# Column norms of phi: from ScalarE squares of a slot-major copy to GpSimd squares and TensorE sums of the channel-major copy

## The chip, the cores and the metric

The kernel runs on the eight cores of one Trainium2 chip, each core with two of the sixteen sequences and with no traffic between cores. The metric is the device time of one execution in microseconds, that of the slowest core. The engines of a core are TensorE (PE; its weight loads are listed apart as PEld), VectorE (DVE), ScalarE (ACT), GpSimd (POOL) and the queue that issues DMAs (SyncE, SP).

## The reference

One layer: token, position and type embeddings with a layer norm; an attention that inverts a 64x64 landmark kernel by iteration (12 heads, 6 iterations); and a soft mixture of 32 experts with 32 slots each. The part around the change is the routing of the mixture, where `phi` holds one column of 192 channels for each of 1024 slots and every column is divided by its norm:

```python
def _l2norm(v, axis):
    n = jnp.sqrt(jnp.sum(v * v, axis=axis, keepdims=True))
    return v / jnp.maximum(n, EPS)
xn = _l2norm(x, axis=2)
phin = scale * _l2norm(phi, axis=0)
logits = jnp.einsum('bld,des->bles', xn, phin)
d_w = jax.nn.softmax(logits, axis=-1)
c_w = jax.nn.softmax(logits.reshape(b, l, E * S), axis=-1)
slots = jnp.einsum('bld,bles->besd', xn, d_w)
h = jax.nn.gelu(jnp.einsum('besd,edh->besh', slots, w1) + b1[:, None, :], approximate=False)
eo = jnp.einsum('besh,ehd->besd', h, w2) + b2[:, None, :]
return jnp.einsum('bkd,blk->bld', eo.reshape(b, E * S, d), c_w)
```

The norms of `phi` depend on no token. They are needed when the logits are computed, after the attention.

## The kernel before

Every engine has its own program, written out by hand in the order in which it runs, and engines wait for each other by semaphores; there is no scheduler. In what follows 0 and 1 are the two sequences of a core.

SyncE issues the loads in this order: ids, constants (`rows`), and after the first gathered tokens the projection weights `wT`, then `phT` (`phi` slot-major: 128 slots on partitions, 8 chunks of 192 channels), then `phn` (`phi` channel-major: 96 channels on partitions, two halves, 1024 slots), `pT`, and the weights of the first three expert pairs (L303 to L324).

The front of the kernel, up to the first iteration, runs so. GpSimd gathers the tokens; VectorE embeds and normalises them. TensorE transposes the normed rows (L1097), ScalarE copies them to SBUF as `xT` (`copy_rowsT`, L509), TensorE computes queries and keys (`queries_keys`, L1106) and values (L1120), ScalarE copies these out (L513, L514, L518). From the keys GpSimd makes landmarks (L404, L406), from the queries VectorE makes a block-diagonal `qbd` (L753 to L756), and TensorE computes the scores of the landmarks (`scores`, L1115). VectorE takes maxima (`bank_max(0)`, L765, L766), ScalarE exponentials (`exp32_direct(0)`, L540, L543), VectorE scales the landmark kernel (`kernel2(0)`, L791, L794) and then does maxima and differences of sequence 1 (`max2(1)` to `diff3(1)`). TensorE transposes the results (`transpose_k2`, L1153; `transpose_k3`, L1159), ScalarE copies them, TensorE squares (`square_k2`, L1172), spreads a scale (`spread_scale`, L1177), multiplies by the values (`kernel3_v`, L1181), and with VectorE's `first_X` and `first_w` the first Newton step can start: `square(0, 0, c)`, L1193. That step also waits for two halves of a block-diagonal copy `gbd`, the upper from ScalarE (`state_bd`, L561), the lower from GpSimd (`state_bd`, L446). Six Newton iterations with L1193 and L1201 follow, then the projection, the routing and sixteen expert pairs (L1368, L1385), the end (L1401).

The norms of `phi` run beside this front. ScalarE squares `phT` in place and sums each chunk along the channels (`sum_phi`, L524): four chunks between `copy_rowsT(0)` and `copy_rowsT(1)`, four between `copy_values(0)` and `copy_qk(1)`. GpSimd, behind the landmarks of sequence 1, guards the sums against zero (L410), raises them to -1/2 (L413), multiplies by the scale (L415) and repeats each along 96 elements (L419, `phb`). TensorE transposes `phb` in two groups of four (`spread_phi`, L1139), which puts the factors of 512 slots on 96 partitions; ScalarE copies each group to `phrow` (L581); GpSimd multiplies `phn` by it in four products of 96x512 (`unit_columns`, L438). `unit_columns(0)` stands ahead of GpSimd's `state_bd(0, 0, c)`, behind six memsets and the four products of the block-diagonal landmarks `kbd` (L423 to L430). `keep_warm` are matmuls of the identity whose results nobody reads (L1088).

The order of the calls on ScalarE around the change is this:

```python
copy_rowsT(0)
sum_phi(range(0, 4))
copy_rowsT(1)
copy_qk(0)
copy_values(0)
sum_phi(range(4, ES // P))
copy_qk(1)
copy_values(1)
```

Of the kernel before, what the change touches and what calls it, by code (L numbers as in the profile page):

```python
# [7 lines left out]
ALU = mybir.AluOpType  # L8
ACT = mybir.ActivationFunctionType
AX = mybir.AxisListType  # L10

P = 128
CORES = 8
LN_EPS = 1e-5
NORM_EPS2 = 1e-24
# [3 lines left out]
KD = 96  # L19


def build(nc, ids_d, tok_w, rows_d, w_qkvT, w_projT, phi, phiT, w1, b1, w2, b2, out):
    S, B = ids_d.shape[0], ids_d.shape[1] // 2
    C = tok_w.shape[1]
# [23 lines left out]
    with ExitStack() as ctx:  # L48
# [32 lines left out]
        wT = one("wT", [KD, NK, 3, 2 * P])  # L81
        phT = one("phT", [P, ES // P, C])
        phs = one("phs", [P, ES // P])
        phr = one("phr", [P, ES // P])
        phb = one("phb", [P, ES // P, KD])
        phrow = one("phrow", [KD, ES])

# [81 lines left out]
        def sems(text):  # L169
            return [ctx.enter_context(nc.semaphore(n)) for n in text.split()]  # L170

        def sem_list(name, n):
            return [ctx.enter_context(nc.semaphore(f"{name}{k}")) for k in range(n)]

        ids_in, consts_in, qkv_weights_in, out_weights_in, phi_in, phiT_in, b2_in = sems("ids_in consts_in qkv_weights_in out_weights_in phi_in phiT_in b2_in")

# [4 lines left out]
        (identity_ready, masks_ready, memsets_done, pads_ready, blocks_zeroed, type_rows_ready, type_added,  # L181
         phi_summed, phi_guarded, phi_rooted, phi_scaled, phi_rows, phi_spread_psum, phi_spread, phi_ready) = sems(
            "identity_ready masks_ready memsets_done pads_ready blocks_zeroed type_rows_ready type_added "
            "phi_summed phi_guarded phi_rooted phi_scaled phi_rows phi_spread_psum phi_spread phi_ready")
        (a_embedded, a_embedding_normed,
# [116 lines left out]
        def _(sp):  # L302
# [4 lines left out]
            sp.dma_start(wT[:, :, :, 0:C], w_qkvT).then_inc(qkv_weights_in, 16)  # L307
            sp.dma_start(phT[:, :, :], phiT).then_inc(phiT_in, 16)
            sp.dma_start(phn[:, :, :], phi).then_inc(phi_in, 16)
# [55 lines left out]
        def _(pool):  # L365
# [42 lines left out]

            pool.wait_ge(phi_summed, ES // P)
            pool.tensor_scalar(phs[:, :], phs[:, :], NORM_EPS2, 0.0, ALU.max, ALU.add).then_inc(phi_guarded, 1)  # L410
            pool.wait_ge(phi_guarded, 1)
# [94 lines left out]
        def _(act):  # L506
# [12 lines left out]

            def sum_phi(chunks):  # L520

                act.wait_ge(phiT_in, 16)
                for c in chunks:
                    act.activation(phT[:, c, :], phT[:, c, :], ACT.Square, accum_out=phs[:, c:c + 1]).then_inc(phi_summed, 1)  # L524

            copy_rowsT(0)
            sum_phi(range(0, 4))
            copy_rowsT(1)
            copy_qk(0)
            copy_values(0)  # L530
            sum_phi(range(4, ES // P))
            copy_qk(1)
# [12 lines left out]
            def copy_k2T(l):  # L545
                act.wait_ge(a_kernel2T_psum, now(l))
                for c in range(2):
                    act.activation(k2T[l][:, pairs(c), :], bank[l][c][:, 0:3 * (P + 1)].rearrange("p (q n) -> p q n", q=3), ACT.Copy).then_inc(a_kernel2T, 1)
# [29 lines left out]
            def spread_phi(c):  # L578

                act.wait_ge(phi_spread_psum, c + 1)  # L580
                act.activation(phrow[:, 512 * c:512 * c + 512], bank[1][0][0:KD, :], ACT.Copy).then_inc(phi_spread, 1)  # L581
# [3 lines left out]
            exp32_direct(0)  # L585
            spread_phi(0)
            act.wait_ge(a_diff2, 1)
            act.activation(e2[1][:, :, :], e2[1][:, :, :], ACT.Exp).then_inc(a_exp2, 1)
            copy_k2T(0)
            copy_k3T(0)  # L590
            spread_phi(1)
            act.wait_ge(a_diff3, 1)
            act.activation(e3[1][:, :, :], e3[1][:, :, :], ACT.Exp).then_inc(a_exp3, 1)
            copy_k2T(1)
            for c in range(2):
# [85 lines left out]
        def _(dve):  # L681
# [79 lines left out]
            def bank_max(l):  # L761

                dve.wait_ge(a_scores32_psum, now(l))
                for a in range(NP // 2):
                    dve.tensor_reduce(nm2[l][:, 2 * a:2 * a + 2], s32(l)[:, a, :, P:P + M], AX.X, ALU.max, negate=True)  # L765
                    dve.tensor_reduce(nm3[l][:, 2 * a:2 * a + 2], s32(l)[:, a, :, 0:P], AX.X, ALU.max, negate=True).then_inc(a_bank_max, 1)  # L766
# [316 lines left out]
        def _(pe):  # L1083
# [46 lines left out]
            values(1)  # L1130
            scores(1)
            def spread_phi(c):

                pe.wait_ge(phi_rows, 1)
                pe.wait_ge(a_values, 2)
                if c > 0:
                    pe.wait_ge(phi_spread, c)
                for j in range(4):
                    last = pe.transpose(bank[1][0][0:KD, P * j:P * j + P], phb[:, 4 * c + j, :], ident[:, 0:P])  # L1139
                last.then_inc(phi_spread_psum, 1)  # L1140

            spread_phi(0)
            keep_warm(WARM1, bank[0][0])

# [95 lines left out]
            transpose_k3(0)  # L1240
            spread_phi(1)
            transpose_column_sums(0)
            square_k2(0)
            pe.wait_ge(phi_spread, 2)
            spread_scale(0)
# [216 lines left out]
```

## Time and profile before

| | us |
|---|---|
| time, median of 3 runs | 201.11 (199.44 to 203.78) |
| span of the profiled execution, slowest of 8 cores (core 4) | 199.1 |
| spans of the eight cores in it | 194.9 to 199.1 |
| busy in core 4: TensorE, VectorE, ScalarE, GpSimd | 178.0, 153.9, 77.9, 41.9 |

Of the profiled execution the span is recorded, from the first to the last instruction of a core, and not the time of the whole execution; the median of the runs lies 2.0 us above this span. A fp32 matmul stands in the profile as two records of TensorE and two weight loads. The granted clock of TensorE is given as a share of its full 2.4 GHz. A row of the timeline gives start, duration, engine, line, operation, tiles and shapes, and in brackets the idle time of the engine before it and what ended that; rows of neighbouring like instructions are merged, with their count behind the x.

### The profile page before, as it was taken

The numbers are of one execution on the slowest core, as the hardware profiler recorded it, in microseconds if no ns is written. First come the engines' busy times: TensorE is split into PE (matmuls) and PEld (weight loads), VectorE is DVE, ScalarE is ACT, GpSimd is POOL, SyncE is SP. The second block draws the span as 40 slices with busy tenths as digits, with TensorE's granted clock in tenths as the row PEclk, the third lists the DMA queues.
The fourth block names the chain that finished last, engine by engine and source line by source line (L and its number), as shares of the span: only waits on it lengthen the run. The fifth ranks groups of instructions, "written<-read, shape, count | busy, mean of one in ns | idle before, by whom it ended". The sixth has DMA issues, their size and how long they took to land.

```text
span 199.1 us, 4239 instructions; the slowest of 8 cores (194.9 to 199.1 us)
## 1 busy us (share of the span) xinstructions
PE 178.0 (89%) x1572; PEld 131.5 (66%) x1572; DVE 153.9 (77%) x423; ACT 77.9 (39%) x217; POOL 41.9 (21%) x78
## 2 busy tenths in 40 slices
PE   4946997899999999989899996597599999999994
PEld 4945997788999999954242462472584747474782
DVE  5685359957797995767899899999999867676824
ACT  2006266265687887012375530121104141414122
POOL 5551399355122222016004300000000000000000
PEclk9998599999999999999999999589799999999999
DMA  4499999989998900000019999999999999996001
GB/s 61 128 253 242 239 356 288 268 204 283 360 260 240 246 35 2 0 8 0 0 14 307 279 296 286 390 246 241 408 248 228 383 282 233 340 370 224 7 3 40
DMA packets 7621, 41.30 MB, mean 207 GB/s; under 512 B 1088, under 2 KB 2080, under 8 KB 5456
## 3 DMA queue, kind: packets, MB, share of 16 engines
q1 hardware_dynamic: 7504, 40.83, 71.0%
q8 instruction: 13, 0.21, 0.5%
q0 software_dynamic: 96, 0.20, 0.3%
q14 instruction: 8, 0.07, 0.1%
HBM read 40.82 MB, written 0.20 MB: 206 GB/s over the span
## 4 chain that ended last, share of the span: by engine, by line
PE 79%; DMA 7%; DVE 5%; issue 4%; ACT 3%; SPq 0%
PE ps L1368 21%; PE ps L1385 18%; PE ps L1201 8%; PE ps L1193 8%; DMA phT<-phiT_dram 5%; PE ps L1326 3%; PE ps L1338 3%; PE ps L1401 3%; DMA h<-tok_w_dram,ids 2%; PE ps L1106 2%; PE ps L1115 2%; PE ps L1181 2%; PE ps L1236 1%; PE ps L1210 1%; DVE k L794 1%
## 5 line engine op out<-in xcount | busy, mean ns | idle before, releaser
L1036 DVE STREAM_TRANSPOSE hT<-hg 64x192 f32<-64x192 f32 x128 | 47.7, 373 | 7.0 <-ACT hg L648 4.8
L1368 PE MATMUL ps<-w1t,xs 65*32 65x384 f32 (+1 forms) x512 | 43.1, 486 | 0.8 <-ACT xs L639 0.8
L1385 PE MATMUL ps<-w2t,hT 128*64 128x192 f32 x384 | 36.9, 354 | 7.1 <-issue 7.1
L1385 PEld LDWEIGHTS ps<-w2t,hT 128*64 128x64 f32 x384 | 30.7, 149 | 15.2 <-issue 11.8
L1368 PEld LDWEIGHTS ps<-w1t,xs 65*32 65x32 f32 (+1 forms) x512 | 16.3, 109 | 25.2 <-issue 21.4
L648 ACT ACTIVATE hg<-ps 128x384 f32<-128x384 f32 x32 | 15.4, 490 | 27.0 <-PE ps L1368 16.6
L670 ACT ACTIVATE eo<-ps 32x192 f32<-32x192 f32 x32 | 10.3, 322 | 34.7 <-PE ps L1385 27.2
L1201 PE MATMUL ps<-tt,ybd 128*128 128x128 f32 x144 | 17.6, 276 | 0.0
L1193 PE MATMUL ps<-g,gbd 128*128 128x128 f32 x144 | 17.3, 276 | 0.0
L1201 PEld LDWEIGHTS ps<-tt,ybd 128*128 128x128 f32 x144 | 16.8, 192 | 0.7 <-issue 0.7
L1047 DVE COPY eo<-ps 32x192 f32<-32x192 f32 x32 | 11.1, 347 | 7.9 <-PE ps L1385 7.4
L1193 PEld LDWEIGHTS ps<-g,gbd 128*128 128x128 f32 x144 | 16.6, 192 | 0.2 <-issue 0.2
L567 ACT ACTIVATE ybd<-ps 64x192 f32<-64x192 f32 x48 | 15.5, 323 | 2.4 <-PE ps L1193 1.3
L1055 DVE STREAM_TRANSPOSE cwT<-dw 32x256 f32<-32x256 f32 x32 | 13.9, 436 | 0.6
L446 POOL TENSOR_SCALAR gbd<-g 64x192 f32<-64x192 f32 x24 | 8.4, 350 | 26.3 <-DVE g L859 19.2
L1088 PE MATMUL ps<-ident 128*128 128x128 f32 x62 | 10.7, 340 | 2.6 <-DMA ids<-ids_dram 2.6
L1088 PEld LDWEIGHTS ps<-ident 128*128 128x128 f32 x62 | 10.1, 253 | 2.8 <-issue 2.8
L561 ACT ACTIVATE gbd<-g 64x192 f32<-64x192 f32 x24 | 8.2, 361 | 7.8 <-DVE g L859 5.1
L850 DVE SCALAR_TENSOR_TENSOR tt<-g,ps 128x240 f32<-128x240 f32 (+1 forms) x24 | 8.7, 364 | 3.0 <-ACT ybd L567 3.0
L859 DVE SCALAR_TENSOR_TENSOR g<-wf,ps 128x240 f32<-128x240 f32 x20 | 7.7, 402 | 3.3 <-PE ps L1201 3.3
L854 DVE SCALAR_TENSOR_TENSOR wf<-g,ps 128x240 f32<-128x240 f32 (+1 forms) x24 | 8.7, 364 | 0.0
L1401 PE MATMUL ps<-eo,cwT 128*128 128x192 f32 x32 | 7.3, 351 | 0.1
(169 smaller groups left out, 229.4 us busy)
## 6 DMA issues: line engine op xcount, KB each, us to landing
w2t<-w_dram SPq DMA_DIRECT2D x16, 1152.0 KB, 15.0
w1t<-w_dram SPq DMA_DIRECT2D x16, 768.0 KB
w1t<-w_dram SPq DMA_DIRECT2D x16, 384.0 KB
phT<-phiT_dram SPq DMA_DIRECT2D x1, 768.0 KB, 9.0
phn<-phi_dram SPq DMA_DIRECT2D x1, 768.0 KB, 11.7
rows<-rows_dram SPq DMA_DIRECT2D x1, 576.5 KB, 5.3
wT<-w_qkvT_dram SPq DMA_DIRECT2D x1, 432.0 KB, 5.9
w1t<-b_dram SPq DMA_DIRECT2D x16, 6.0 KB
```

What stands on the lines that cost most here:

```text
L567: act.activation(half(ybd[l], q)[:, pairs(c), M * q:M * q + M], half(pA(l, c), q)[:, :, 0:M], ACT.Copy, scale=1.0 / 256).then_inc(a_square ...
L648: act.activation(hg[p % 2][:, e, :], hid(p, e), ACT.Gelu).then_inc(x_gelu, 1)
L670: last = act.activation(eo[q % 2][SL * x:SL * x + SL, b, :], out_quarter(q, x, b), ACT.Copy)
L1036: last = dve.transpose(half(hT[p % 4], f)[:, e, :, side(b, p % 2), :], half(hg[p % 2], b)[:, e, HQ * f:HQ * f + HQ].rearrange("p (c s) -> ...
L1047: last = dve.tensor_copy(eo[q % 2][SL * x:SL * x + SL, b, :], out_quarter(q, x, b))
L1055: last = dve.transpose(cwT[n:n + SL, :, b, SL * r:SL * r + SL], cw[b][SL * r:SL * r + SL, :, :].rearrange("p (q e) s -> p q e s", e=EQ)[:, ...
L1088: mm(where[:, 0:P], ident[:, 0:P], ident[:, 0:P], start=True, stop=True)
L1193: last = mm(pA(l, c)[:, p, :], gbd[l][:, NP // 2 * c + p, :], g[l][:, NP // 2 * c + p, :], start=True, stop=True)
L1201: last = mm(pZ(l, c)[:, p, :], ybd[l][:, NP // 2 * c + p, :], tt[l][:, NP // 2 * c + p, :], start=True, stop=True)
L1368: last = mm(hid(p, e)[n:n + SL, :], xs[k][:, EP * p + e, b, :], w1t[q][0:CHUNKS[k] + k, k, e, HW * t:HW * t + HW], start=(k == 0), stop=(k ...
L1385: last = mm(ps[n:n + R, OUT_BANKS[q % 2], C * r:C * r + C], hT[p % 4][:, e, c, :, :].rearrange("p b s -> p (b s)"), w2t[p % SLOTS][:, e, c ...
L1401: mm(ps[:, SUM_BANKS[b], 0:C], cwT[:, q, b, :], eo[q % 2][:, b, :], start=False, stop=(q == NQ - 1)).then_inc(x_combined_psum, 1)
```

## The change

`phT` and its load are dropped, and with them ScalarE's `sum_phi`. GpSimd squares the channel-major `phn` into a new tile `phq`, four products of 96x512, behind the landmarks of sequence 1. TensorE sums the squares over the channels: for each of 8 chunks of 128 slots and each of 2 halves of the channels a matmul with the squares as weights and a column of ones as the moving operand, 16 matmuls, into one PSUM bank. VectorE takes the guard against zero out of PSUM, between `bank_max(0)` and `kernel2(0)`; GpSimd goes on from there with the power, the scale and the repeat as before. `phrow` now lies in the first half of `phq`. The first `spread_phi` on TensorE moves from ahead of `keep_warm` to behind `transpose_k3(0)`, the second from there to behind `square_k2(0)`; on ScalarE both copies move back as well.

```diff
-            sp.dma_start(phT[:, :, :], phiT).then_inc(phiT_in, 16)
             sp.dma_start(phn[:, :, :], phi).then_inc(phi_in, 16)
...
-            pool.wait_ge(phi_summed, ES // P)
-            pool.tensor_scalar(phs[:, :], phs[:, :], NORM_EPS2, 0.0, ALU.max, ALU.add).then_inc(phi_guarded, 1)
+            pool.wait_ge(phi_in, 16)
+            for k in range(NK):
+                for c in range(2):
+                    n = slice(512 * c, 512 * c + 512)
+                    pool.tensor_tensor(phq[:, k, n], phn[:, k, n], phn[:, k, n], ALU.mult).then_inc(phi_squared, 1)
+
             pool.wait_ge(phi_guarded, 1)
...
-            def sum_phi(chunks):
-
-                act.wait_ge(phiT_in, 16)
-                for c in chunks:
-                    act.activation(phT[:, c, :], phT[:, c, :], ACT.Square, accum_out=phs[:, c:c + 1]).then_inc(phi_summed, 1)
-
             copy_rowsT(0)
-            sum_phi(range(0, 4))
             copy_rowsT(1)
             copy_qk(0)
             copy_values(0)
-            sum_phi(range(4, ES // P))
             copy_qk(1)
...
             exp32_direct(0)
-            spread_phi(0)
             act.wait_ge(a_diff2, 1)
             act.activation(e2[1][:, :, :], e2[1][:, :, :], ACT.Exp).then_inc(a_exp2, 1)
             copy_k2T(0)
             copy_k3T(0)
-            spread_phi(1)
+            spread_phi(0)
             act.wait_ge(a_diff3, 1)
             act.activation(e3[1][:, :, :], e3[1][:, :, :], ACT.Exp).then_inc(a_exp3, 1)
+            spread_phi(1)
...
             bank_max(0)
+            dve.wait_ge(phi_sums_psum, 1)
+            dve.tensor_scalar(phs[:, :], bank[1][0][:, 0:ES // P], NORM_EPS2, None, ALU.max).then_inc(phi_guarded, 1)
             dve.wait_ge(a_exp2, NP)
             kernel2(0)
...
+            def sum_phi():
+
+                pe.wait_ge(phi_squared, 2 * NK)
+                pe.wait_ge(a_values, 2)
+                for c in range(ES // P):
+                    for k in range(NK):
+                        last = mm(bank[1][0][:, c:c + 1], phq[:, k, P * c:P * c + P], ident[0:KD, P:P + 1], start=(k == 0), stop=(k == NK - 1))
+                last.then_inc(phi_sums_psum, 1)
+
...
-            spread_phi(0)
+            sum_phi()
             keep_warm(WARM1, bank[0][0])
...
             transpose_k3(0)
-            spread_phi(1)
+            spread_phi(0)
             transpose_column_sums(0)
             square_k2(0)
+            spread_phi(1)
             pe.wait_ge(phi_spread, 2)
             spread_scale(0)
```

TensorE, from the scores of sequence 1 to `spread_scale(0)` (`kk1`, `qbd1`: operands of these scores; `k20`, `e30`: the landmark kernel and the exponentials of sequence 0; `csb0`: the scale). Before:

```order
L1115 MATMUL ps<-kk1,qbd1 128x192 x5
L1139 MATMUL ps<-ident,phb 96x128 [waits a_values,phi_rows]
L1139 MATMUL ps<-ident,phb 96x128 x3
L1088 MATMUL ps<-ident 128x128 x4
L1153 MATMUL ps<-ident,k20 128x129 [waits a_exp3,a_kernel2_bd]
L1153 MATMUL ps<-ident,k20 128x129 x5
L1159 MATMUL ps<-ident,e30 128x128 [waits a_exp3]
L1159 MATMUL ps<-ident,e30 128x128 x5
L1139 MATMUL ps<-ident,phb 96x128 [waits phi_spread,a_values,phi_rows]
L1139 MATMUL ps<-ident,phb 96x128 x3
L1164 MATMUL ps<-ident,k2T0 6x128 [waits a_kernel2T]
```

The same place of TensorE now:

```order
L1112 MATMUL ps<-kk1,qbd1 128x192 x5
L1135 MATMUL ps<-ident,phq 128x1 [waits a_values,phi_squared]
L1135 MATMUL ps<-ident,phq 128x1 x15
L1085 MATMUL ps<-ident 128x128 x4
L1158 MATMUL ps<-ident,k20 128x129 [waits a_exp3,a_kernel2_bd]
L1158 MATMUL ps<-ident,k20 128x129 x5
L1164 MATMUL ps<-ident,e30 128x128 [waits a_exp3]
L1164 MATMUL ps<-ident,e30 128x128 x5
L1144 MATMUL ps<-ident,phb 96x128 [waits phi_rows]
L1144 MATMUL ps<-ident,phb 96x128 x3
L1169 MATMUL ps<-ident,k2T0 6x128 [waits a_kernel2T]
```

Where the first four transposes of `phb` stood, the sixteen sums now wait for the squares; those transposes took the place of the second four, which moved behind `square_k2(0)`.

VectorE, from the scores' maxima to `kernel2(0)` (`nm20`, `nm30`: maxima of sequence 0; `r20`, `s20`, `k20`, `e20`: its landmark kernel). Before:

```order
L766 TENSOR_REDUCE nm30<-ps 128x2
L765 TENSOR_REDUCE nm20<-ps 128x2
L766 TENSOR_REDUCE nm30<-ps 128x2
L791 RECIPROCAL r20<-s20 128x6 [waits a_exp2]
L794 TENSOR_TENSOR k20<-e20,r20 64x6x64 [waits a_inv_sums2]
```

The same place of VectorE now:

```order
L761 TENSOR_REDUCE nm30<-ps 128x2
L760 TENSOR_REDUCE nm20<-ps 128x2
L761 TENSOR_REDUCE nm30<-ps 128x2
L825 TENSOR_SCALAR phs<-ps 128x8 [waits phi_sums_psum]
L786 RECIPROCAL r20<-s20 128x6 [waits a_exp2]
```

A wait for the sums of TensorE stands between the last maximum and the reciprocal.

GpSimd, from the landmarks of sequence 1 to the repeat of the factors (`phs`, `phr`, `phb`: sums, factors, factors repeated). Before:

```order
L404 TENSOR_TENSOR kl<-kk 128x128 [waits a_keys]
L406 TENSOR_SCALAR kk<-kl 128x2x64 [waits a_key_pairs_summed]
L410 TENSOR_SCALAR phs<-phs 128x8 [waits phi_summed]
L413 TENSOR_TENSOR phr<-phs,expo 128x8 [waits consts_in,phi_guarded]
L415 TENSOR_SCALAR phr<-phr,rows 128x8 [waits phi_rooted]
L419 TENSOR_SCALAR phb<-phr 128x768 [waits phi_scaled]
```

The same place of GpSimd now:

```order
L403 TENSOR_TENSOR kl<-kk 128x128 [waits a_keys]
L405 TENSOR_SCALAR kk<-kl 128x2x64 [waits a_key_pairs_summed]
L412 TENSOR_TENSOR phq<-phn 96x512 [waits phi_in]
L412 TENSOR_TENSOR phq<-phn 96x512 x3
L416 TENSOR_TENSOR phr<-phs,expo 128x8 [waits consts_in,phi_guarded]
L418 TENSOR_SCALAR phr<-phr,rows 128x8 [waits phi_rooted]
```

Four products took the place of the guard, and the power behind them waits for the guard on VectorE.

## Rows read from the trace of the kernel before

**Rows 1.** Spans and granted clock of two of the cores

```profile
core 4: 199.1 us, clock 0.957
...
core 6: 194.9 us, clock 0.974
```

**Rows 2.** The chain that ended last, core 4: start us, us, what

```profile
7.59 8.99 DMA phT<-phiT_dram
...
16.60 1.49 ACT phT L524 x8
...
18.51 3.65 PE ps L1106 x16
22.16 3.63 PE ps L1115 x12
...
28.62 0.20 DVE r L791
...
40.67 1.58 PE ps L1193 x12
...
82.02 0.57 PE ps L1293 x12
```

**Rows 3.** Timeline of core 4, front of the kernel

```profile
12.82 0.42 PE L1097 MATMUL ps<-ident,xn 128*96 128x128 f32 x2 [2.74 <-DVE xn L725]
...
16.60 0.36 ACT L524 ACTIVATE phT<-phT 128x192 f32<-128x192 f32 x1 [2.95 <-DMA phT<-phiT_dram]
...
18.48 3.39 PEld L1106 LDWEIGHTS ps<-xT,wT 96*128 96x128 f32 x16 [2.08 <-issue]
18.51 3.65 PE L1106 MATMUL ps<-xT,wT 96*128 96x128 f32 x16 [1.81 <-ACT xT L509]
...
23.98 0.35 POOL L406 TENSOR_SCALAR kk<-kl 128x128 f32<-128x128 f32 x1
...
28.67 1.06 PE L1088 MATMUL ps<-ident 128*128 128x128 f32 x8
...
39.12 0.78 POOL L446 TENSOR_SCALAR gbd<-g 64x192 f32<-64x192 f32 x2 [3.16 <-DVE g L816]
```

**Rows 4.** Timeline of core 6, front of the kernel

```profile
18.36 2.22 PE L1115 MATMUL ps<-kk,qbd 128*128 128x192 f32 x12
...
20.73 0.27 POOL L410 TENSOR_SCALAR phs<-phs 128x8 f32<-128x8 f32 x1
...
21.07 2.12 PE L1115 MATMUL ps<-kk,qbd 128*128 128x192 f32 x12
...
23.40 0.19 DVE L791 RECIPROCAL r<-s 128x6 f32<-128x6 f32 x1 [1.11 <-ACT e L540]
...
29.49 2.79 POOL L438 TENSOR_TENSOR phn<-phn,phrow 96x512 f32<-96x512 f32 x2
29.73 2.96 DVE L794 TENSOR_TENSOR k<-e,r 64x384 f32<-64x384 f32 x2
...
35.61 1.58 PE L1193 MATMUL ps<-g,gbd 128*128 128x128 f32 x12
```

**Rows 5.** DMA issues of core 4: KB each, us from issue to landing

```profile
phn<-phi_dram SPq DMA_DIRECT2D x1, 768.0 KB, 11.7
```

**Rows 6.** Groups by line and form, core 4, 9 to 45: busy us, mean ns

```profile
L438 POOL TENSOR_TENSOR phn<-phn,phrow 96x512 f32<-96x512 f32 x4 | 5.0, 1280 | 0.1
...
L1181 PE MATMUL ps<-v,k3T 128*128 128x80 f32 x22 | 2.9, 281 | 0.0
...
L419 POOL TENSOR_SCALAR phb<-phr 128x768 f32<-128x768 f32 x1 | 0.8, 831 | 0.1
```

**Rows 7.** Windows of core 4: busy PE, PEld, DVE, ACT, POOL; PEclk; DMA share; GB/s

```profile
18.50:21.00 2.50, 2.49 (x12) 2.50 (x13) 1.58 (x3) 1.99 (x11) 1.01 (x2) 0.52 1.02 305
...
124.00:126.00 2.00, 0.00 (x0) 0.00 (x0) 1.92 (x6) 0.49 (x1) 0.00 (x0) 0.61 0.99 405
126.00:128.00 2.00, 1.40 (x10) 1.22 (x12) 1.91 (x6) 0.49 (x1) 0.00 (x0) 0.50 1.02 413
```

More of the change, by code:

```diff
@@ L19, with build @@
 KD = 96
-def build(nc, ids_d, tok_w, rows_d, w_qkvT, w_projT, phi, phiT, w1, b1, w2, b2, out):
+def build(nc, ids_d, tok_w, rows_d, w_qkvT, w_projT, phi, w1, b1, w2, b2, out):
     S, B = ids_d.shape[0], ids_d.shape[1] // 2
@@ L81, in build @@
         wT = one("wT", [KD, NK, 3, 2 * P])
-        phT = one("phT", [P, ES // P, C])
+        phq = one("phq", [KD, NK, ES])
+        phrow = phq[:, 0, :]
         phs = one("phs", [P, ES // P])
@@ L85, in build @@
         phb = one("phb", [P, ES // P, KD])
-        phrow = one("phrow", [KD, ES])
         hb = two("hb", [P, C])
@@ L173, in sem_list @@
             return [ctx.enter_context(nc.semaphore(f"{name}{k}")) for k in range(n)]
-        ids_in, consts_in, qkv_weights_in, out_weights_in, phi_in, phiT_in, b2_in = sems("ids_in consts_in qkv_weights_in out_weights_in phi_in phiT_in b2_in")
+        ids_in, consts_in, qkv_weights_in, out_weights_in, phi_in, b2_in = sems("ids_in consts_in qkv_weights_in out_weights_in phi_in b2_in")
         a_row_stats, a_row_mean_var = sem_list("a_row_stats", 2), sem_list("a_row_mean_var", 2)
@@ L181, in build @@
         (identity_ready, masks_ready, memsets_done, pads_ready, blocks_zeroed, type_rows_ready, type_added,
-         phi_summed, phi_guarded, phi_rooted, phi_scaled, phi_rows, phi_spread_psum, phi_spread, phi_ready) = sems(
+         phi_squared, phi_sums_psum, phi_guarded, phi_rooted, phi_scaled, phi_rows, phi_spread_psum, phi_spread, phi_ready) = sems(
             "identity_ready masks_ready memsets_done pads_ready blocks_zeroed type_rows_ready type_added "
-            "phi_summed phi_guarded phi_rooted phi_scaled phi_rows phi_spread_psum phi_spread phi_ready")
+            "phi_squared phi_sums_psum phi_guarded phi_rooted phi_scaled phi_rows phi_spread_psum phi_spread phi_ready")
         (a_embedded, a_embedding_normed,
@@ L1131, in _ @@
             scores(1)
+            def sum_phi():
[5 more added lines that the diff above has]
+                last.then_inc(phi_sums_psum, 1)
             def spread_phi(c):
                 pe.wait_ge(phi_rows, 1)
-                pe.wait_ge(a_values, 2)
                 if c > 0:
@@ L1436 @@
     phi = lay(np.asarray(inputs["L0_ffn_phi"]).reshape(C // KD, KD, -1).transpose(1, 0, 2))
-    phiT = lay(np.asarray(inputs["L0_ffn_phi"]).reshape(C, -1, P).transpose(2, 1, 0))
     w_qkvT = lay(np.asarray(inputs["L0_attn_w_qkv"]).T.reshape(C // KD, KD, 3, C).transpose(1, 0, 2, 3))
@@ L1445 @@
     shared = [
-        ("tok_w", inputs["L0_tok_tok_w"]), ("rows", rows), ("w_qkvT", w_qkvT), ("w_projT", w_projT), ("phi", phi), ("phiT", phiT),
+        ("tok_w", inputs["L0_tok_tok_w"]), ("rows", rows), ("w_qkvT", w_qkvT), ("w_projT", w_projT), ("phi", phi),
         ("w1", w1), ("b1", inputs["L0_ffn_b1"]), ("w2", w2), ("b2", inputs["L0_ffn_b2"]),
```

## The prediction

> **What bounds the kernel now.** I read the cores first: the time is that of the slowest of eight, and in the profiled execution core 4 is the slowest, 4.2 us behind core 6 [rows 1]. Then the chain of waits of core 4 from the start: ScalarE waits for `phT` until 16.60, then `xT` of the second sequence is copied, and the two pieces of TensorE that follow, the queries and keys (L1106) and the scores (L1115), take 3.65 and 3.63 us [rows 2]. From 40.67, the first Newton square (L1193), to the end the chain is almost nothing but TensorE: 199.1 - 40.67 = 158.4 us that the change does not touch. So the question is when that square starts. Then the timeline of core 4: ScalarE sat idle 2.95 us for `phT`, TensorE 1.81 us for `xT` behind it (from 16.70 to 18.51), and after that wait sixteen records took 3.65 us [rows 3]. Core 6 got `phT` earlier and hardly waited: its scores began at 18.36, the norms' chain on GpSimd (L410) at 20.73, VectorE's `kernel2(0)` (L791) at 23.40 and the square at 35.61 [rows 4]. Core 4 had its landmarks on GpSimd, behind which the norms stand, done at 24.33, `kernel2(0)` at 28.62 and the square at 40.67 [rows 2, 3]. From `kernel2(0)` to the square both need the same time: 12.05 and 12.2 us. That is the stretch by which I carry a delay through.
>
> **The change, part by part.**
>
> *ScalarE loses the wait for `phT` and eight squares.* Core 4 then runs as core 6 does now: landmarks done on GpSimd and the scores of the first sequence finished by 20.7, where core 4 had 24.3 and 25.8 [rows 2 to 4]. The gain at that place is 3.6 to 5.2 us on core 4 and nothing on core 6. What is late next on core 4 is no longer a transfer: `phn` now stands in the queue where `phT` stood, which landed at 16.6; before, behind `phT`, it took 11.7 us to land [rows 2, 5]. Both are earlier than or close to 20.7, so the squares wait for GpSimd's own order, not for the DMA.
>
> *GpSimd gains four squares and loses one small operation.* The nearest row is its product of the same 96x512 shape, L438, at 1280 ns [rows 6]: 4 x 1.28 = 5.1 us, from 20.75 to 25.85. Nothing hides them; the norms' chain and all that GpSimd has behind it move back by that. The 0.27 us of L410 go [rows 4]. The Trainium skill (GPSIMD Engine Reference, 3.1 Elementwise — side-by-side cycle accounting) gives about 2.6 cycles at 1.2 GHz for an element of a two-input operation, and 4.1 Engine selection in the same page sends elementwise products to VectorE; an estimate from it is 512 x 2.6 / 1.2 = 1.1 us, four of them 4.4, and the sum would end 0.7 us earlier. The row decides.
>
> *TensorE gains the sums.* 16 matmuls, each a 96x128 weight load and one moving column, are 32 records in the profile (one matmul shows as two). No row has one column. Bounds: the shortest records, L1293 with 32-column weights, are 12 in 0.57 us, so 32 x 0.048 = 1.5 us; at the half clock the 128-column records of L1106 are 16 in 3.65 us, so 32 x 0.228 = 7.3 us [rows 2]. Nearest at the full clock is L1181 with 80 moving columns, 2.9 us for 22 records: 32 x 0.132 = 4.2 us [rows 6]. At the half clock the weight loads of L1106 alone took 3.39 for 16, so 32 x 0.212 = 6.8 us [rows 3].
>
> *Which clock?* On core 4 the clock granted fell to half (0.52) after the 1.81 us wait [rows 3, 7]. In the expert stage TensorE ran nothing in 124 to 126 and the clock granted went to 0.61 there and 0.50 behind it [rows 7]; all eight cores fell in that place. In the changed kernel TensorE finishes the second scores near 23.2 (core 6: 21.07 + 2.1) and waits for the squares until 25.85, 2.6 us; then come 32 records with one column each. I hold that the fall to 1.2 GHz comes on nearly every core, during the sums: ten records at 0.132 and 22 at 0.212, 6.0 us, end at 31.85. The Trainium skill (TensorE: Matmul & The Clock Gate, part 1) has it that the throttled state is the default and activity releases it; by that rule a pause followed by so little work is a risk for the sums and for what follows them, and the rows agree.
>
> *VectorE gains a wait ahead of `kernel2(0)`.* The guard of the norms moves from GpSimd to VectorE, because the sums lie in PSUM, and it is written between `bank_max(0)` and `kernel2(0)`. In order behind it stand `kernel2(0)`, `max2(1)`, `diff2(1)`, `max3(1)`, `diff3(1)`, and for these wait TensorE's transposes, ScalarE's exponentials of the second sequence and, through all of it, the square. So the norms, which were beside the attention, are now in its path: `kernel2(0)` starts at 31.85 + 0.2 = 32.05 instead of 28.62 on core 4 (+3.4) and 23.40 on core 6 (+8.65) [rows 2, 4].
>
> *From there to the square.* 12.1 us as before, plus: the warming matmuls (1.06 us [rows 3]) and the twelve transposes behind them at the half clock, some 2 us more of which 1 is beside VectorE; both `spread_phi` and their ScalarE copies now before `spread_scale(0)`, one after the other, some 1 us. On GpSimd, core 6 needs 32.28 - 21.0 = 11.3 us from the end of the guard to the end of the first two products of L438 [rows 4] (norms' root, repeat, six memsets, four products for the landmarks, then L438); here that ends at 43.3. Core 4 had GpSimd waiting 3.16 us ahead of L446 [rows 3], so this slack is used up, but it is not last. The collision of VectorE's L794 with L438 (2.96 us beside 2.79 on core 6 [rows 4]) is neither gained nor lost. Square at 32.05 + 12.1 + 2.0 = 46.2.
>
> *One transfer of 768 KB less* later on: worth nothing, the chain has no DMA after `phT`.
>
> **Sum.** 46.2 - 40.67 = 5.5 us later on core 4; core 6 ends at 46.2 + (194.9 - 35.61) = 205.5, core 4 at 46.2 + 158.4 = 204.6. The slowest core's span goes from 199.1 to about 205, by 5.9 us. What lies around the span is not recorded; the median of the runs, 201.11, is 2.0 above this span, and I carry the 5.9 over to it: 207.0 us. About 2% (4.0 us) is what a measurement of this kernel tells from no change.
>
> **The rivals.**
>
> *A. The clock holds through the sums.* For it: TensorE was idle 2.74 us before 12.82 on core 4 and its clock did not fall [rows 3]. Against: here the pause goes on, in effect, through the sums. Then the sums take 4.2 us, to 30.05, `kernel2(0)` starts at 30.25, and 12.1 + 0.8 later, at 43.1 at most and 42 without any extra, the square: +1.3 to +2.4, so 202.4 to 203.5. No measurable change.
>
> *B. Not slower but faster: the norms stay inside VectorE's own wait.* Place: the new wait on VectorE. It decides by whether the sums are there when the exponentials are. Squares at the pace of GpSimd's one-input row L419 (831 ns for 768 elements [rows 6], 0.55 for 512) end at 22.95, sums at L1293's pace run from 23.2 to 24.7, and `kernel2(0)` starts at 24.9, 3.7 before core 4's 28.62: 197.4. Over 2% faster needs it ahead of about 24.6. Against: both prices are the shortest in the trace, of other shapes.
>
> *C. GpSimd becomes the bound as well.* Squares stretched by VectorE as L794 and L438 stretch each other, the half clock held longer than the transposes, and `gbd` (L446) behind 11.3 us of GpSimd after a guard at 33: 33 + 11.3 + 1.5 of collision + 0.8 = 46.6 for `gbd`, and the second sequence's products behind that. Square near 48.5: 209.3.
>
> **Chances.** Forecast 0.64, A 0.22, B 0.04, C 0.10. Forecast by itself 204 to 209, of which a fifth lies under 205.1. Slower by over 2%: 0.64 x 0.82 + 0.10 + a little of A = 0.64. Faster: 0.03 from B. Within 2%: 0.33. The range goes from 202.0 (A with no extra) to 210.5 (C).
>
> **What would show it.** Right: GpSimd's four squares at 1.25 to 1.3 us from about 20.7; TensorE idle 2 to 3 us before the sums, then 32 records in 5 to 7 us with the granted clock falling to half; VectorE idle some 9 us before the guard; `kernel2(0)` near 32 on all cores, the first square at 45 to 47; everything after it as long as before. The early half clock at 18.5 gone. Wrong: sums in under 4.5 us with the clock at 1.0 (A), VectorE not waiting (B), or GpSimd ending the wait of the first square (C).

## The result, and the profile after

The changed kernel takes 206.98 us in the median of four runs (205.64 to 208.23), the kernel before beside it 201.81 (199.44 to 203.78): a ratio of 1.036, with a 95% interval of 1.029 to 1.042. It is slower: each of its four runs took longer than each of the four before. Timed again on another chip, beside some of the experiments, it took 205.93 us in the median of six runs against 199.34, 1.031 (1.026 to 1.037). The two medians of the first comparison are of all runs, and their quotient is 1.026; the ratios with their intervals, and the times below, leave out runs in which a die ran slower at a lower clock throughout.

The cores of the profiled execution (208.0 us, 1.8 around the span) against [rows 1]; a core's span goes with its clock:

```profile
core 0: 204.2 us, clock 0.941
core 1: 199.2 us, clock 0.974
core 2: 198.9 us, clock 0.974
core 3: 204.3 us, clock 0.942
core 4: 201.9 us, clock 0.949
core 5: 206.2 us, clock 0.942
core 6: 199.5 us, clock 0.974
core 7: 201.9 us, clock 0.958
```

The slowest is now core 5. Its timeline around the change, one fence each for TensorE, GpSimd and VectorE (start us, duration us, what, idle time before and what ended it; L1103 queries and keys, L1112 scores, L412 the squares, L1135 the sums, L825 the guard, L786 and L789 `kernel2`, L1085 warming matmuls, L1158 the transposes, L441 and L449 GpSimd's products with the norms and its `gbd`):

```profile
13.05 0.42 PE L1094 MATMUL ps<-ident,xn 128*96 128x128 f32 x2 [3.55 <-DVE xn L720]
...
14.38 3.17 PE L1103 MATMUL ps<-xT,wT 96*128 96x128 f32 x16
...
22.95 2.12 PE L1112 MATMUL ps<-kk,qbd 128*128 128x192 f32 x12
26.57 6.47 PE L1135 MATMUL ps<-ident,phq 96*128 96x1 f32 x32 [1.51 <-POOL phq L412]
32.91 2.06 PE L1085 MATMUL ps<-ident 128*128 128x128 f32 x8
34.75 2.79 PE L1158 MATMUL ps<-ident,k 128*128 128x129 f32 x12
...
41.24 0.38 PE L1182 MATMUL ps<-ident,csb 6*128 6x6 f32 x2 [0.68 <-ACT phq L576]
```

```profile
22.50 4.02 POOL L412 TENSOR_TENSOR phq<-phn 96x512 f32<-96x512 f32 x4
...
42.03 2.81 POOL L441 TENSOR_TENSOR phn<-phn,phq 96x512 f32<-96x512 f32 x2
44.93 0.78 POOL L449 TENSOR_SCALAR gbd<-g 64x192 f32<-64x192 f32 x2
```

```profile
33.08 0.17 DVE L825 TENSOR_SCALAR phs<-ps 128x8 f32<-128x8 f32 x1 [8.91 <-PE ps L1135]
33.17 0.18 DVE L786 RECIPROCAL r<-s 128x6 f32<-128x6 f32 x1
33.38 1.14 DVE L789 TENSOR_TENSOR k<-e,r 64x384 f32<-64x384 f32 x2
```

The squares, 1.0 us each (4.02 / 4), begin behind the landmarks. TensorE ends the scores at 25.07 and waits 1.51 us for the squares. Then come the sums, 6.47 us, and VectorE, which had waited 8.91 us, does the guard and `kernel2(0)` at 33.17 (before: 28.62 on core 4, 23.40 on core 6 [rows 2, 4]). The windows show TensorE's clock (last columns: PEclk, DMA share, GB/s), first of core 5, then of core 2:

```profile
13.50:17.00 3.50, 3.50 (x19) 3.50 (x19) 3.00 (x9) 0.38 (x1) 0.59 (x1) 0.51 0.98 291
...
27.00:33.00 6.00, 6.00 (x31) 6.00 (x30) 0.00 (x0) 0.00 (x0) 0.00 (x0) 0.51 1.01 335
33.00:37.40 4.40, 4.40 (x22) 4.40 (x22) 4.15 (x8) 0.52 (x1) 3.88 (x8) 0.50 1.01 208
```

```profile
27.00:33.00 6.00, 6.00 (x39) 5.82 (x40) 4.58 (x9) 1.17 (x3) 4.29 (x9) 0.72 1.05 341
```

On core 5 the granted clock is at half (1.2 of 2.4 GHz) from the sums to the end of the transposes. On core 2 it held through the sums and fell at their end; TensorE's timeline there:

```profile
24.48 3.73 PE L1135 MATMUL ps<-ident,phq 96*128 96x1 f32 x32 [1.51 <-POOL phq L412]
28.07 1.79 PE L1085 MATMUL ps<-ident 128*128 128x128 f32 x8
29.75 2.57 PE L1158 MATMUL ps<-ident,k 128*128 128x129 f32 x12
...
40.70 1.58 PE L1198 MATMUL ps<-g,gbd 128*128 128x128 f32 x12 [0.18 <-ACT gbd L556]
```

All eight cores fell: 0, 3, 4 and 5 during the sums (5.88 to 6.47 us), 1, 2, 6 and 7 at their end (3.73 to 3.93 us). The first Newton square begins at 45.7 to 45.8 us on cores 0, 3 and 5, at 43.4 on core 4 and at 40.7 to 42.3 on the others. The chain of core 5 from there (start, duration, what):

```profile
45.75 1.58 PE ps L1198 x12
...
164.45 27.09 DMA w2t<-w_dram
191.89 4.13 PE ps L1391 x48
```

45.75 against 40.67 is 5.1 us, and to the end it is 206.2 - 45.75 = 160.45 us, 2.0 more than on core 4 before: the last but one of the expert weights came late on this core. 5.1 + 2.0 = 7.1 = 206.2 - 199.1.

### The profile page after: what moved, and what is told of

It reads as the page before. It is cut to its first block, busy times and chain, and to the rows that moved or that the text cites. A ratio compares the mean times of both kernels' runs of the same rounds, so it can differ in the third digit from the quotient of the medians.

```text
span 206.2 us, 4290 instructions; the slowest of 8 cores (198.9 to 206.2 us)
## 1 busy us (share of the span) xinstructions
PE 183.9 (89%) x1604; PEld 137.9 (67%) x1604; DVE 154.8 (75%) x424; ACT 75.4 (37%) x201; POOL 45.7 (22%) x81
## 4 chain that ended last, share of the span: by engine, by line
PE 69%; DMA 16%; issue 5%; DVE 4%; POOL 3%; ACT 2%; SPq 0%; POOLq 0%
PE ps L1391 14%; DMA w2t<-w_dram 13%; PE ps L1374 13%; PE ps L1206 8%; PE ps L1198 8%; PE ps L1332 3%; PE ps L1135 3%; PE ps L1344 3%; DMA rows<-rows_dram 3%; PE ps L1103 2%; POOL phq L412 2%; PE ps L1158 2%; PE ps L1085 2%; PE ps L1186 1%; PE ps L1241 1%
## 5 line engine op out<-in xcount | busy, mean ns | idle before, releaser
L1391 PEld LDWEIGHTS ps<-w2t,hT 128*64 128x64 f32 x384 | 31.5, 149 | 16.4 <-issue 13.6
L1374 PEld LDWEIGHTS ps<-w1t,xs 65*32 65x32 f32 (+1 forms) x512 | 16.2, 109 | 25.3 <-issue 21.4
L1085 PE MATMUL ps<-ident 128*128 128x128 f32 x62 | 11.1, 348 | 3.1 <-DMA ids<-ids_dram 3.1
L449 POOL TENSOR_SCALAR gbd<-g 64x192 f32<-64x192 f32 x24 | 8.4, 350 | 22.6 <-DVE g L856 19.2
L1085 PEld LDWEIGHTS ps<-ident 128*128 128x128 f32 x62 | 10.3, 256 | 3.2 <-issue 3.2
L1135 PE MATMUL ps<-ident,phq 96*128 96x1 f32 x32 | 6.5, 336 | 1.5 <-POOL phq L412 1.5
```

The costliest lines, as they stand in the source:

```text
L1085: mm(where[:, 0:P], ident[:, 0:P], ident[:, 0:P], start=True, stop=True)
L1135: last = mm(bank[1][0][:, c:c + 1], phq[:, k, P * c:P * c + P], ident[0:KD, P:P + 1], start=(k == 0), stop=(k == NK - 1))
L1374: last = mm(hid(p, e)[n:n + SL, :], xs[k][:, EP * p + e, b, :], w1t[q][0:CHUNKS[k] + k, k, e, HW * t:HW * t + HW], start=(k == 0), stop=(k ...
L1391: last = mm(ps[n:n + R, OUT_BANKS[q % 2], C * r:C * r + C], hT[p % 4][:, e, c, :, :].rearrange("p b s -> p (b s)"), w2t[p % SLOTS][:, e, c ...
```

## The experiments

The theory: the norms' chain (squares, sums, guard) now lies in the attention's path. The rivals: the price is VectorE's new wait alone; or the fall of the clock alone; or GpSimd, late with what stands behind the squares. The edits are shown shortened. What all kernels share is the first Newton square; from there to the end the cores of these executions took 156.9 to 163.3 us, 158.5 to 159.4 in the mean of each kernel. The table has the sums and the starts of that square from the timelines of all eight cores of each profiled execution. Its fourth column counts the square from the end of the second scores on the same core, which takes out what happened earlier in that execution. Its last column is the span in the mean of the eight cores, with the range over the runs: the time is that of the slowest core, and one late core moves it.

| kernel | sums, us | first square, us | from the second scores' end, us | mean start of the 8 | time, us | mean span, us |
|---|---|---|---|---|---|---|
| before | none | 35.6 to 40.7 | 12.2 to 13.7 | 37.5 | 201.8 median; beside the experiments 199.3 to 199.7 | beside the experiments 196.2 (195.1 to 197.6) |
| after | 3.73 to 6.47 | 40.7 to 45.8 | 17.7 to 21.0 | 43.3 | 207.0 median | 202.4 (201.5 to 203.7) |
| after, again | 3.75 to 6.21 | 42.6 to 45.6 | 17.8 to 21.1 | 44.0 | 205.9 median | 202.5 (201.8 to 203.5) |
| guard later | 3.73 to 5.90 | 41.0 to 45.9 | 17.8 to 21.2 | 43.8 | 206.2, 207.0 | 202.7, 203.1 |
| wide sums, pause filled | 3.84 | 40.9 to 42.6 | 17.7 to 17.9 | 41.6 | 206.0, 204.7 | 201.1, 201.1 |
| wide sums only | 3.84 | 42.3 to 44.6 | 17.8 to 18.2 | 42.9 | 205.6 | 202.2 |
| pause filled only | 3.73 to 5.43 | 41.2 to 45.9 | 17.7 to 19.6 | 43.6 | 206.9 | 202.5 |
| no squares | 3.63 to 4.68 | 39.3 to 42.6 | 16.2 to 17.5 | 40.9 | 202.7 to 205.4 | 199.9 (199.3 to 200.4) |
| no sums | 0.39 | 37.7 to 40.9 | 14.4 to 14.5 | 39.2 | 202.1, 203.9, 206.7 | 198.4 (197.6 to 199.4) |
| squares on ScalarE | 3.74 | 40.0 to 43.5 | 17.0 to 19.4 | 41.6 | 205.1 median | 200.3 (199.7 to 200.6) |
| norms' chain aside | 3.74 | 37.5 to 42.2 | 13.8 to 15.6 | 39.4 | 200.9 median | 197.6 (196.9 to 198.6) |
| before, sums later | none | 35.6 to 38.6 | 12.4 to 13.8 | 37.4 | 199.8, 200.7 | 196.3, 195.9 |

**The guard later on VectorE.**

```
-dve.wait_ge(phi_sums_psum, 1)                 # ahead of kernel2(0)
-dve.tensor_scalar(phs, bank[1][0][:, 0:8], NORM_EPS2, None, ALU.max)
 kernel2(0); max2(1); diff2(1); max3(1); diff3(1)
+dve.wait_ge(phi_sums_psum, 1)
+dve.tensor_scalar(phs, bank[1][0][:, 0:8], NORM_EPS2, None, ALU.max)
```

> The kernel after, with the guard (the maximum with the epsilon, on VectorE) moved from ahead of kernel2(0) to behind diff3(1); nothing else differs. Theory (the sums stand in TensorE's own order, ahead of the transposes that the attention waits for): kernel2(0) on VectorE begins some 8 us earlier, at about 25 us instead of 33.2 on the profiled core, but the first transposes still begin only behind the last sum, so what is gained is only kernel2(0) and the first k scaling beside the sums, 1 to 1.5 us: the time falls from 207.0 to 205.5 to 206 us. Rival (VectorE's wait for the sums is the whole price): nearly all of the added 5 us returns, 201.5 to 203 us.

Measured: 206.2 and 207.0 us, no gain. The timeline of core 5, VectorE and TensorE:

```profile
25.39 2.01 DVE L789 TENSOR_TENSOR k<-e,r 64x384 f32<-64x384 f32 x2
26.45 5.90 PE L1135 MATMUL ps<-ident,phq 96*128 96x1 f32 x32 [1.52 <-POOL phq L412]
...
32.22 2.05 PE L1085 MATMUL ps<-ident 128*128 128x128 f32 x8
...
34.06 2.79 PE L1158 MATMUL ps<-ident,k 128*128 128x129 f32 x12
```

`kernel2(0)` scales at 25.39, 8 us earlier, and is done before the sums have well begun. The transposes that need it start 1.7 us behind the last sum, as in the kernel after (34.75 - 33.04), because the warming matmuls stand between. Counted from the second scores the square comes no earlier than in the kernel after (17.8 to 21.2 us against 17.7 to 21.1). So VectorE's wait, 8.91 us long in the profile after, cost nothing by itself there: the sums, in TensorE's own order, hold the attention. The rival falls, and so does the 1 to 1.5 us that the theory expected.

**The clock: wider sums and a filled pause.** Each sum moves 128 columns of ones instead of one; and six warming matmuls (twelve records) stand ahead of the sums.

```
-last = mm(bank[1][0][:, c:c+1], phq[:, k, P*c:P*c+P], ident[0:KD, P:P+1], ...)
+last = mm(bank[1][0][:, c:c+P], phq[:, k, P*c:P*c+P], ones[:, :], ...)
+keep_warm(6, bank[0][0])     # ahead of sum_phi()
```

> The kernel after, with the sums' moving operand 128 columns of ones instead of one column (each matmul writes 128 columns, of which one stays), and six matmuls of the warming kind put between scores(1) and the sums, where TensorE now waits 1.5 us for the squares. It does more work on TensorE and no less elsewhere. Rival to test (the granted clock's fall during and behind the sums carries the price): the sums take 3.7 to 4.2 us on every core, the granted clock stays at 1.00 through the transposes behind them, the first Newton square begins at 41 to 42.5 us on every core instead of at 45.7 on the slowest, and the time is 202.5 to 204 us. Theory that the price is the path itself (squares, sums, guard) and the clock only decides which core is last: the sums do not get shorter, the first square stays at 45 to 46 us and the time is 206 to 208 us.

> The kernel after, with the 128-column operand of ones in the sums alone, without the six matmuls that filled the pause ahead of them. Theory (a sum of one column lets TensorE do almost nothing but load weights, and that is what the clock falls on): the granted clock stays at 1.00 in the sums and the transposes on at least seven of eight cores, the sums take 3.8 us, the first Newton square begins at 41 to 43 us. Rival (the pause of 1.5 us ahead of the sums is what the clock falls on): the clock falls on all or nearly all cores as in the kernel after, to sums of 5.5 to 6.5 us on about half of them.

> The kernel after, with six matmuls of the warming kind in the pause between scores(1) and the sums, and the sums' operand left at one column. Theory (the one-column sums are what the clock falls on): it still falls on most cores, later than in the kernel after, with 3.73 us of sums where it holds and up to 5.5 us where it falls inside. Rival (the pause): the clock holds on all cores and the sums take 3.73 us.

Measured with both: the sums take 3.84 us on every core, the clock stays at 1.00 through the transposes, the first square begins at 40.9 to 42.6. With the operand alone the clock holds at 1.00 in 26 to 34 us on all eight cores; with the filled pause alone the sums start without a wait worth naming, and the clock still falls on all eight, during the sums or within 1.1 us of their end. First core 1 with the operand alone, in two windows, then core 7 with the filled pause alone, in one window and in TensorE's timeline:

```profile
26.00:30.00 4.00, 3.38 (x30) 3.38 (x31) 0.00 (x0) 0.85 (x4) 0.57 (x1) 1.00 0.97 175
30.00:34.00 4.00, 3.36 (x31) 3.17 (x30) 3.35 (x7) 0.85 (x2) 3.07 (x5) 1.00 0.98 364
```

```profile
30.00:34.00 4.00, 4.00 (x20) 4.00 (x21) 1.03 (x4) 0.00 (x0) 0.85 (x1) 0.50 1.04 327
```

```profile
27.50 5.36 PE L1135 MATMUL ps<-ident,phq 96*128 96x1 f32 x32 [0.32 <-POOL phq L412]
32.73 2.06 PE L1085 MATMUL ps<-ident 128*128 128x128 f32 x8
34.58 2.26 PE L1159 MATMUL ps<-ident,k 128*128 128x129 f32 x12
```

So the one-column sums, in which one moving column follows each load of weights, bring the fall, and the pause doesn't. The other profiled executions agree: in all five with one column the clock fell on every core during the sums or within 2 us of their end, and in all four with 128 columns it held on every core through the sums. 127 more columns cost 0.1 us in all (3.84 against 3.73). The clock is worth some 3 us of the first square where it falls during the sums (17.7 to 17.9 us behind the second scores, against 20.5 to 21.0 on cores 0, 3, 4 and 5 of the kernel after), and nothing where it falls at their end (17.7 to 17.9 on the other four); 1.7 us in the mean of the starts. It is not the whole price, since the mean still stands 4.1 us behind that of the kernel before. In the time the gain can't be told: 204.7 and 206.0 us stand 3% above the kernel before beside them (199.0 to 199.5), where the kernel after stood 3.1 to 3.6% above; the mean span is 1.3 to 1.5 us shorter than that of the kernel after. On core 7, the slowest with both edits though its first square began at 40.9, TensorE's end reads:

```profile
188.88 5.80 PE L1396 MATMUL ps<-w2t,hT 128*64 128x192 f32 x48 [3.04 <-DVE hT L1036]
...
195.46 4.12 PE L1396 MATMUL ps<-w2t,hT 128*64 128x192 f32 x48
```

It waited 3.04 us late in the experts and then ran one group at 5.80 instead of 4.12 us, 4.7 us given back that have nothing to do with the norms. The profile puts this wait down to VectorE's transposes; but on core 1 the same transposes ran until 188.6 us while these matmuls began at 185.6. Core 7's DMA engines were still half busy in 186 to 190 us (share 0.54, core 1: 0.07), so late expert weights are likely, but not shown. With the clock at full, the wait that ended last in front of the square is GpSimd's, and the transposes now wait 0.64 us for `kernel2(0)`, so that VectorE's wait is no longer quite hidden; core 6 with both edits:

```profile
26.29 3.84 PE L1139 MATMUL ps<-ones,phq 96*128 96x128 f32 x32 [0.17 <-POOL phq L415]
...
31.66 1.61 PE L1163 MATMUL ps<-ident,k 128*128 128x129 f32 x12 [0.64 <-DVE k L792]
...
42.62 1.58 PE L1203 MATMUL ps<-g,gbd 128*128 128x128 f32 x12 [0.83 <-POOL gbd L452]
```

**Without the squares, and without the sums.**

```
-pool.tensor_tensor(phq[:, k, n], phn[:, k, n], phn[:, k, n], ALU.mult)   # x4
-pe.wait_ge(phi_squared, 2 * NK)
+pe.wait_ge(phi_in, 16)           # and mm(..., phn[...], ...)
```

> The kernel after, without GpSimd's four squares of phi: TensorE sums phi itself over the channels (same instructions, same place), and the guard's bound is 1.0. So the norms' squares are left out of the computation. The sums can begin as soon as scores(1) ends. Theory (most of the 4.0 us of squares lies beside scores(1), 1.5 us of them is waited for on TensorE): the sums begin 1.5 us earlier, at about 25.1 instead of 26.6 us on the slowest core, and the time falls by 1 to 2 us, to 205 to 206 us. If the pause ahead of the sums is also what lets the clock fall in them, the sums take 3.7 instead of 6.5 us and the time is 202 to 203.5 us. Rival (GpSimd's squares delay GpSimd's later work too): by 4 us or more.

```
-for c in range(8):
-    for k in range(NK):
-        last = mm(bank[1][0][:, c:c+1], phq[:, k, P*c:P*c+P], ident[0:KD, P:P+1], ...)
+last = mm(bank[1][0][:, 0:8], phq[:, 0, 0:P], ident[0:KD, 0:8], start=True, stop=True)
```

> The kernel after with two matmul records in place of the thirty-two of the channel sums, and a guard of 1.0: so the channel sums are left out of the computation, while the squares, TensorE's wait for them, the guard and the rest of the norms' chain stay. Theory (the sums' own 3.7 us, and 2 to 3 us more on cores whose clock falls in them, stand on the path to the first Newton square): the first Newton square begins at 37.5 to 40.5 us on all cores, and the time falls from 205.9 to 200 to 202 us. Rival (the wait for the squares and the guard already set the place of kernel2(0), the sums lie beside kernel2's own chain): less than 2 us is gained, 204 us or more.

Without the squares the sums begin at 22.7 to 26.2 us, 23.9 in the mean instead of 25.5, and the first square 2.4 us earlier in the mean; 202.7 to 205.4 us, 1.024 (1.013 to 1.035) of the kernel before. The gain of 1.6 at the sums agrees with the theory (1.5 us of the squares were waited for), and the mean span is 2.5 to 2.7 us shorter, not the rival's 4. The time is a little under what the theory gave: the sums take 4.68 us at most, since the clock fell later in them, though it fell on all cores here too. Without the sums the clock holds on all cores in 21 to 38 us, and the first square begins at 37.7 to 40.9, nearly as expected, only 1.7 us behind the kernel before in the mean: sums and clock together are 4.1 us (43.3 - 39.2) of the 5.8 (43.3 - 37.5). The mean span agrees: 198.4 us, some 4 under the kernel after (202.4 to 202.5) and some 2 over the kernel before. The time, 1.028 (1.020 to 1.037) of the kernel before, hardly shows it: 202.1 in the profiled run as the theory has it, but 203.9 and 206.7 in the others. In each of these two a single core came late (202.1 us where the next took 199.3, and 204.9 where the next took 200.0); why is not known. TensorE of core 7, the latest of the profiled run:

```profile
28.05 0.39 PE L1133 MATMUL ps<-ident,phq 96*128 96x8 f32 x2 [1.66 <-POOL phq L412]
...
40.93 1.58 PE L1196 MATMUL ps<-g,gbd 128*128 128x128 f32 x12 [0.83 <-POOL gbd L449]
```

**The squares on ScalarE**, wide sums, the guard later, no warming matmuls behind the sums.

```
 copy_values(0)
+square_phi(0)      # ACT.Square, 2 of 96x512
 copy_qk(1)
+square_phi(1)
 copy_values(1)
```

> A version that takes away each part of the price: the squares go to ScalarE (two of 96x512 behind copy_values(0), two behind copy_qk(1)), the sums have the 128-column operand, the guard stands behind diff3(1) on VectorE, and the warming matmuls behind the sums are gone. Theory (price = wait for squares + sums + fall of the clock; with all of it hidden but the sums): sums begin at the end of scores(1), 23.0 to 25.0 us, and take 3.8 us, the first Newton square begins at 38 to 40 us on every core (before: 35.6 to 40.7), and the time is within 1% of the kernel before, 5 to 6 us under the kernel after. Rival (something else of the change costs, such as the norms' chain on GpSimd coming late for the bases of the Newton iteration): still 203 us or more.

Measured: 205.1 us in the median, 1.024 (1.018 to 1.029), beside 1.031 of the kernel after. The sums begin at the end of scores(1) and end at 26.6 to 29.9 us, where they ended at 28.2 to 33.0 in the kernel after, and yet the first square begins at 40.0 to 43.5, not at the expected 38 to 40. Core 3, TensorE:

```profile
26.16 3.74 PE L1141 MATMUL ps<-ones,phq 96*128 96x128 f32 x32
...
34.12 1.03 PE L1150 MATMUL ps<-ident,phb 128*96 128x128 f32 x4 [2.23 <-POOL phb L419]
...
38.97 0.38 PE L1187 MATMUL ps<-ident,csb 6*128 6x6 f32 x2 [0.68 <-ACT phq L581]
...
43.48 1.58 PE L1203 MATMUL ps<-g,gbd 128*128 128x128 f32 x12
```

The same core's ScalarE (two of the squares) and VectorE (the guard):

```profile
22.35 1.14 ACT L524 ACTIVATE phq<-phn 96x512 f32<-96x512 f32 x2
...
30.87 0.16 DVE L836 TENSOR_SCALAR phs<-ps 128x8 f32<-128x8 f32 x1
```

The theory missed a part: behind the guard stand GpSimd's root, scale and repeat (1.66, 0.28 and 0.83 us), and TensorE's spread waits for them 2.23 us. Some 1 us of that is this version's own: behind `diff3(1)` the guard begins at 30.87, when the sums had ended at 29.90. In the kernel after the guard stood directly behind the sums, and warming matmuls and transposes at half clock stood between, and TensorE waited for the repeat on none of the cores; which of the two covered more was not taken apart. On six of the eight cores the clock falls between 32 and 35 us, around this wait. So the rival that GpSimd's part of the chain comes late is right here.

**The whole chain aside**: the version with ScalarE's squares, now with the guard ahead of `diff3(1)`, ScalarE's exponential of sequence 1 ahead of its copies, and this order.

```
 transpose_k2(0); transpose_k3(0)            # TensorE
-spread_phi(0)
 transpose_column_sums(0); square_k2(0)
-spread_phi(1)
+spread_phi(0)
 spread_scale(0); kernel3_v(0)
+spread_phi(1)
-unit_columns(0); state_bd(0, 0, c)          # GpSimd
+state_bd(0, 0, c); unit_columns(0)
```

> The version with the squares on ScalarE (e8), and the rest of the norms' chain set aside from the attention path: the guard one step earlier on VectorE (ahead of diff3(1)), the two spreads of the norms on TensorE behind square_k2(0) and behind kernel3_v(0), ScalarE's exponential for batch 1 ahead of its copies of the spread norms, and GpSimd's products with the norms behind the first base of the Newton iteration instead of ahead of it. Theory (in e8 what was left of the price was TensorE's wait of 2.2 us for the repeated norms, 0.7 for their copy and up to 1.5 for GpSimd's base): the first Newton square begins at 36.5 to 39.5 us, some 3 us earlier than in e8, and the time is within 1% of the kernel before. Rival (the wait only moves to the transposes of batch 1, which need the same bank that the spread norms use): no gain over e8, 2% over the kernel before.

Measured: 1.006 (1.001 to 1.010) of the kernel before; runs from 199.6 to 202.4 us. Of the 3.1% of the kernel after 0.6% is left, and of 6.4 us in the mean span 1.3, each against the kernel before beside it, with the sums still on TensorE and the second copy still not loaded; it does not beat the kernel before. The first square begins within the expected 36.5 to 39.5 us on six cores, at 39.9 and 42.2 on the others. Several steps were moved at once, so the gain is not shared out among them. Core 3:

```profile
23.01 3.74 PE L1142 MATMUL ps<-ones,phq 96*128 96x128 f32 x32
26.59 1.50 PE L1164 MATMUL ps<-ident,k 128*128 128x129 f32 x12
...
34.63 1.61 PE L1164 MATMUL ps<-ident,k 128*128 128x129 f32 x12 [0.68 <-ACT phq L582]
...
37.48 1.58 PE L1204 MATMUL ps<-g,gbd 128*128 128x128 f32 x12
```

The 2.23 us are gone. What the rival named, the transposes of sequence 1 waiting for the spread norms' bank, is there, but only 0.68 us.

**The kernel before, with its sums later on ScalarE.** Four chunks behind `copy_values(0)`, four behind `copy_qk(1)`, so that the wait for `phT` stands no longer ahead of `xT`.

```
 copy_rowsT(0)
-sum_phi(range(0, 4))
 copy_rowsT(1); copy_qk(0); copy_values(0)
-sum_phi(range(4, 8))
+sum_phi(range(0, 4))
 copy_qk(1)
+sum_phi(range(4, 8))
```

> The kernel before, with ScalarE's eight sums over the slot-major copy put one step later: the first four behind copy_values(0) instead of behind the first copy of the transposed rows, the last four behind copy_qk(1). The load of the slot-major copy stays. Theory (before, ScalarE's wait of 2.95 us for that load kept the transposed rows of batch 1 from TensorE for 1.8 us, and the sums have slack later): TensorE's 1.8 us wait goes, kernel2(0) begins 1 to 2 us earlier than before, and the time is 199 to 200.5 us beside 201 to 202 for the kernel before. Rival (the early wait lies beside other work on the slowest core, or the sums now hold back values(1) by their 3 us): no difference, 201 to 202 us, or 1 us slower.

Measured: 199.8 and 200.7 us, beside 199.0 to 199.5 of the kernel before: no gain. The latest first square moves from 40.7 to 38.6, the mean by 0.1 us only. Core 4 of the execution that the prediction read lay 3.2 us behind the mean of its eight; what the late load of `phT` costs is not the common case, and taking the wait away buys the time next to nothing.

## Why the prediction was right, and where not

The forecast was 207.0 us and slower; measured were 206.98 and a ratio of 1.036. That the norms, which were beside the attention, now lie in its path, is what the runs show; the way into it was another, TensorE's order and not VectorE's wait. The terms were off in both directions and made each other good, so that the agreement to 0.02 us is luck:

- *Start of the squares at 20.75.* Held on cores 1, 2, 4 and 6 (20.0 to 21.0); on the slowest 22.5. Core 5 was late without `phT`: TensorE waited 3.55 us for the normed rows, the clock fell (0.51 in 13.5 to 17.0), and queries and keys took 3.17 instead of 2.02 us. That the slowest core "runs as core 6 does" once `phT` is gone failed, by 1.8 us.
- *Squares 5.1 us, "nothing hides them".* 4.02 us; as forecast 2.5 us of the squares lay beside the second scores, so TensorE's pause was 1.51 us, not 2.6. L438 was the wrong row for size: its 1.28 us is a product of two tensors. Whether the one tensor read twice makes the difference is not shown. The Trainium skill's estimate in the prediction (GPSIMD Engine Reference, 3.1), 1.1 us, was nearer to the 1.0 us measured.
- *Sums 6.0 us.* 6.47 on the slowest core. 3.73 / 32 = 0.117 us each at the full clock (taken: 0.132); the mix of two levels was right in size.
- *Half clock on nearly every core during the sums.* On four of eight in the first profile, on seven of eight (all but core 4) in that of the other chip. It fell on all, sooner or later. The reason given, the pause and the little work behind it, was half right: the two runs that took them apart show the one-column sums as the cause. That the throttled state is the default and activity lifts it (the Trainium skill, TensorE: Matmul & The Clock Gate, part 1) agrees with the fall after core 5's wait of 3.55 us; in the run with the pause filled the clock fell although the profile has TensorE busy all the while (core 7: 4.00 of 4.00 us, at 0.50), so a busy engine alone did not hold it.
- *VectorE's wait as the way into the path.* Wrong: with the guard behind `diff3(1)`, `kernel2(0)` began 8 us earlier and the square no earlier. The transposes stand behind the sums in TensorE's order, and that does it.
- *Guard to square 12.1 + 2.0 us.* 45.75 - 33.17 = 12.6. The extra was 0.5: on core 5 the clock was back before the squares of `kernel2`, and the two spreads cost one wait of 0.68 us.
- *The rest as before.* 160.45 us; the 158.4 and 159.3 taken were 2.0 and 1.2 too little, by a late load of expert weights on that core.
- *The sum.* Its own ends are 204.6 us on core 4 and 205.5 on core 6, and the slower of them is 6.4 us over 199.1; carried was 5.9 ("about 205"). By its terms the forecast would have been 207.5.
- *Rival A* (the clock holds) is what the wide sums made: the latest first square at 42.6 with the pause filled (it said 42 to 43.1), but 204.7 and 206.0 us where it said 202.4 to 203.5. *Rival B* had no part; *rival C* (GpSimd the bound) shows as 0.8 to 1.0 us in front of the square on most cores where the clock holds, and as 2.23 us in the version with ScalarE's squares.

## What to carry to other kernels

A long wait on an engine says nothing of its price until one has looked at what else holds the instructions behind it: 8.91 us on VectorE were worth nothing, since the sums held the same successors in TensorE's own program order. Work that is beside a critical path on one engine gets into it when it is put into the queue of an engine that is in it; then the place in that queue, and of every later step of the chain, has to be chosen anew, and that gave back four fifths of the loss. Two errors that cancel look like a good prediction: read the terms, not the sum.

## What was not expected of the hardware

A sum over channels as a one-column matmul cost 0.117 us a record, nearly what it costs with 128 columns (3.84 / 32 = 0.12), so that the thin operand saves next to nothing. The granted clock fell from 2.4 to 1.2 GHz during the sums or within 2 us of their end on every core of five profiled executions with one column, also with the pause filled; with 128 columns and the pause left it fell on none of eight, in the sums and the transposes. Four squares of 96x512 with the same operand twice took 1.0 us each on GpSimd, a product of two tensors of that shape 1.28. ScalarE did the same squares at 0.57 us each (1.14 for two).
